# Other order of transfers, row sums and gate in a pipelined two-layer kernel, and query weights loaded first

### What does this kernel compute?

```python
def _L0_xattn_ref(hidden_states, encoder_states, ltor_mask, cross_mask, ...):
    ln_out = layernorm(hidden_states, ln1_s, ln1_b)
    q, k, v = jnp.split(ln_out @ w_qkv + b_qkv, 3, axis=-1)
    ctx = merge_heads(attention(split_heads(q), split_heads(k), split_heads(v), ltor_mask))
    x = hidden_states + ctx @ w_ao + b_ao
    ...
    mlp_out = gelu(layernorm(x, ln3_s, ln3_b) @ w1 + b1) @ w2 + b2
    return x + mlp_out

def _block(x, state, ...):
    xa = _ln(x, ln1_w, ln1_b)
    ...
    w = jnp.exp(-jnp.exp(time_decay + jnp.tanh(xw @ td_w1) @ td_w2)).reshape(b, l, h, s_)
    r = (xr @ Wr.T).reshape(b, l, h, s_)
    k = (xk @ Wk.T).reshape(b, l, h, s_)
    v = (xv @ Wv.T).reshape(b, l, h, s_)
    g = jax.nn.silu(xg @ Wg.T)
    def step(s, rkvw):
        r_t, k_t, v_t, w_t = rkvw
        a = k_t[..., :, None] * v_t[..., None, :]
        out = jnp.einsum('bhi,bhij->bhj', r_t, u * a + s)
        s = a + w_t[..., :, None] * s
        return (s, out)
    _, out = jax.lax.scan(step, s0, rkvw)
    og = out.reshape(b, l, h, s_)
    m = og.mean(-1, keepdims=True)
    va = ((og - m) ** 2).mean(-1, keepdims=True)
    og = ((og - m) / jnp.sqrt(va + 1e-05)).reshape(b, l, e) * gn_w + gn_b
    x1 = x + og * g @ Wo.T
    ...
    return x1 + rr * (kk @ Wfv.T)
```

### What was edited?

ScalarE's queue issues the scan's store in place of SyncE's. On SyncE the load of o comes ahead of s0 and v's parts, and Wg behind the parts. On TensorE both tiles of v stand ahead of the row sums of step 7 (of step 6 in rounds without stage f), and add_rows(a, 1) moves behind the two transposes; in rounds without stage f the first gate tile stands ahead of dev. ScalarE takes v ahead of the rows, and hT3 ahead of xcT, with begin(a, 3) last. At the start w_qkv comes in three parts, the query's first, ahead of the vectors, and ScalarE loads its Sqrt table early and waits for the vectors only after its first root.

```diff
--- before.py
+++ after.py
@@ -102,6 +102,7 @@
         meanvar = sb("meanvar", P, TT, 2)
         std = sb("std", P, TT)
         rstd = sb("rstd", P, TT)
+        warm = sb("warm", P, 1)
 
         S = psum("S", HPG, TT * SEQ)
         O = psum("O", 512)
@@ -137,7 +138,7 @@
 
         vectors_in = sem("vectors_in")
         self_mask_in = sem("self_mask_in")
-        w_qkv_in = sem("w_qkv_in")
+        w_qkv_in = [sem(f"w_{name}1_in") for name in "qkv"]
         weights_in = sem("weights_in")
         biases_in = sem("biases_in")
         consts_made = sem("consts_made")
@@ -265,6 +266,11 @@
                 sp.dma_start(x_new[:, :].rearrange("p (a n) -> p a n", a=TT),
                              T["x"][d, :, :].rearrange("(a p) n -> p a n", p=P)).then_inc(x_in.sem, 16)
 
+            def load_w_qkv(i):
+                sp.dma_start(w_qkv[:, :, i * DM:(i + 1) * DM],
+                             T["w_qkv"].rearrange("(c p) n -> p c n", p=P)[:, :, i * DM:(i + 1) * DM])\
+                    .then_inc(w_qkv_in[i], 16)
+
             def load_enc(d):
                 sp.dma_start(enc[:, :].rearrange("p (a n) -> p a n", a=TT),
                              T["enc"][d, :, :].rearrange("(a p) n -> p a n", p=P)).then_inc(enc_in.sem, 16)
@@ -352,11 +358,13 @@
             x_out.prime(sp)
             load_x(0)
             with nc.allow_non_contiguous_dma(reason="channel vectors, once"):
+                load_w_qkv(0)
                 for name, i in vi.items():
                     sp.dma_start(vec[:, i, :], T[name].rearrange("(c p) -> p c", p=P)).then_inc(vectors_in, 16)
-            sp.dma_start(w_qkv[:, :, :], T["w_qkv"].rearrange("(c p) n -> p c n", p=P)).then_inc(w_qkv_in, 16)
             sp.dma_start(mask[:, 0, :].rearrange("p (a k) -> p a k", a=TT),
                          T["mask_self"].rearrange("(a p) k -> p a k", p=P)).then_inc(self_mask_in, 16)
+            load_w_qkv(1)
+            load_w_qkv(2)
             load_enc(0)
             for i, name in enumerate(("b_ao", "b_co")):
                 sp.dma_start(bias_all[:, i, :], T[name].rearrange("(a n) -> a n", a=1).to_broadcast([P, DM]))\
@@ -757,12 +765,14 @@
 
             first = Filler(Turn(-1, ("next",), ()))
             first.hidden_self(0)
-            pe.wait_ge(w_qkv_in, 16)
+            pe.wait_ge(w_qkv_in[0], 16)
             first.self_q(0)
+            pe.wait_ge(w_qkv_in[1], 16)
             first.self_k(0)
             scores((0, 0, 0))
             first.self_q(1)
             first.self_k(1)
+            pe.wait_ge(w_qkv_in[2], 16)
             for k in range(TT):
                 first.self_v(k)
             run_iterations(pe, iteration)
@@ -1019,8 +1029,8 @@
 
         @block.scalar
         def _(act):
-            act.wait_ge(vectors_in, 16 * N_VECTOR_DMAS)
             act.wait_ge(consts_made, 2)
+            nc.scalar.activation(warm[:, :], eps_col[:, :], ACT.Sqrt, bias=eps_col[:, :])
 
             def root(d, st):
                 act.wait_ge(var_made[st].sem, var_made[st].at(d, 1))
@@ -1173,6 +1183,7 @@
                 softmax(7)
 
             root(0, "next")
+            act.wait_ge(vectors_in, 16 * N_VECTOR_DMAS)
             hidden_self(0)
             self_k(0, 0)
             for j in range(HPG):
@@ -1508,15 +1519,6 @@
                 sp.dma_start(W[name][:, :, :], T[name].rearrange("(c p) n -> p c n", p=P))\
                     .then_inc(shared_in[name].sem, 16)
 
-            def store_scan(s):
-
-                sp.wait_ge(osum_made.sem, osum_made.at(s, 2))
-                alone(sp)
-                by_tile = o_dram[s, :, :].rearrange("(h u j) (e t) -> j e h u t", h=N_HEADS, j=JCOLS, e=2)
-                for m in range(JMOD):
-                    sp.dma_start(by_tile[m // 2, m % 2, :, :, :], osum[m * N_HEADS:(m + 1) * N_HEADS, :, :])\
-                        .then_inc(o_out.sem, 16)
-
             def body(t):
                 l, f, a, s, d = t.stages()
 
@@ -1575,9 +1577,10 @@
                     alone(sp)
                     load_rows(a, ws, w_dram, w_in)
                 if s is not None:
-                    store_scan(s)
-                if a is not None:
-                    load_shared("Wg", (a, "v", 1))
+                    sp.wait_ge(o_out.sem, o_out.at(s, 1))
+                    alone(sp)
+                    sp.dma_start(o[:, :, :], o_dram[s, :, :].rearrange("(c p) t -> p c t", p=P)).then_inc(o_in.sem, 16)
+                if a is not None:
                     sp.wait_ge(begun.sem, begun.at(a, 0))
                     alone(sp)
                     sp.dma_start(s0[:, :, :].rearrange("p i j -> p (i j)"),
@@ -1587,10 +1590,8 @@
                     alone(sp)
                     load_part(a, 0)
                     load_part(a, 1)
-                if s is not None:
-                    sp.wait_ge(o_out.sem, o_out.at(s, 1))
-                    alone(sp)
-                    sp.dma_start(o[:, :, :], o_dram[s, :, :].rearrange("(c p) t -> p c t", p=P)).then_inc(o_in.sem, 16)
+                    load_shared("Wg", (a, "v", 1))
+                if s is not None:
                     sp.wait_ge(out_out.sem, out_out.at(s, 0))
                     alone(sp)
                     sp.wait_ge(x3_out.sem, x3_out.at(s, 1))
@@ -1680,11 +1681,13 @@
                         .then_inc(sx_made.sem, 1)
                     for f_ in range(4):
                         add_xa(a, f_)
+                if a is not None and f is None:
+                    add_xa(a, 4)
                 if s is not None:
                     pool.wait_ge(o_in.sem, o_in.at(s, 2))
                     alone(pool)
                     nc.gpsimd.tensor_tensor(o[:, :, :], o[:, :, :], bv[:, :, :], ALU.add).then_inc(o_made.sem, 1)
-                if a is not None:
+                if a is not None and f is not None:
                     add_xa(a, 4)
                 if s is not None:
                     pool.wait_ge(rstd_made.sem, rstd_made.at(s, 1))
@@ -1908,34 +1911,44 @@
                     pe.wait_ge(*emptied(a, "td1", 0))
                     by_halves(a, "td2", DECAY_RANK, lambda rows, cg: td_w2[rows, cg * P:(cg + 1) * P],
                               lambda rows: tdt[rows, :])
-                if s is not None:
+                if s is not None and (f is not None or a is None):
                     add_rows(s, 6)
                 if f is not None:
                     ff1(t, f, 4)
                 if a is not None:
                     pe.wait_ge(mix_made.sem, mix_made.at(a, 3))
-                    project_T(a, "v", loaded("Wv", a), mixed[:, 0, :, :], (0,))
-                if s is not None:
+                    project_T(a, "v", loaded("Wv", a), mixed[:, 0, :, :])
+                    if s is not None and f is None:
+                        add_rows(s, 6)
+                if s is not None and f is not None:
                     add_rows(s, 7)
                 if a is not None:
-                    project_T(a, "v", W["Wv"], mixed[:, 0, :, :], (1,))
                     pe.wait_ge(mix_made.sem, mix_made.at(a, 4))
                     project_T(a, "r", W["Wr"], mixed[:, 1, :, :])
                     by_halves(a, "mix4", MIX_RANK, lambda rows, cg: maa_w2[rows, 1, cg * P:(cg + 1) * P],
                               lambda rows: t1[rows, 1, :])
+                if s is not None and f is None:
+                    add_rows(s, 7)
                 if f is not None:
                     ff1(t, f, 5)
+
+                def gate(tiles):
+                    pe.wait_ge(mix_made.sem, mix_made.at(a, 5))
+                    project_T(a, "g", loaded("Wg", a), mixed[:, 0, :, :], tiles)
+
+                if a is not None and f is None:
+                    gate((0,))
                 if s is not None:
                     pe.wait_ge(o_made.sem, o_made.at(s, 1))
                     by_group(s, "dev", lambda cg: dev_head[:, :], lambda cg: o[:, cg, :])
                 if a is not None:
-                    pe.wait_ge(mix_made.sem, mix_made.at(a, 5))
-                    project_T(a, "g", loaded("Wg", a), mixed[:, 0, :, :], (0,))
+                    gate((0,) if f is not None else (1,))
                 if s is not None:
                     pe.wait_ge(sq_made.sem, sq_made.at(s, 1))
                     by_group(s, "var", lambda cg: mean_head[:, :], lambda cg: sq[:, cg, :])
                 if a is not None:
-                    project_T(a, "g", W["Wg"], mixed[:, 0, :, :], (1,))
+                    if f is not None:
+                        gate((1,))
                     pe.wait_ge(rk_made.sem, rk_made.at(a, 1))
                     by_group(a, "bonus", lambda cg: u_head[:, cg, :], lambda cg: mixed[:, 1, cg, :])
                 if f is not None:
@@ -1948,9 +1961,6 @@
                 if f is not None:
                     ff2(t, f, 3)
                     ff1(t, f, 6)
-                if a is not None:
-                    add_rows(a, 1)
-                if f is not None:
                     ff1(t, f, 7)
                 if s is not None:
```

(41 more changed lines are left out.)

### What does the profiler show before the change?

The page is one execution under the profiler, slowest core; times in us unless marked ns, Lnnn a source line. Parts: engine busy times, 40 slices in busy tenths (PEclk is TensorE's granted clock), DMA queues, the critical chain, the costliest instruction groups (busy, mean ns, idle before and its releaser), DMA issues.

```text
span 2200.1 us, 28694 instructions
## 1 busy us (share of the span) xinstructions
PE 1916.8 (87%) x11012; PEld 1306.9 (59%) x11012; DVE 1445.2 (66%) x2431; ACT 865.2 (39%) x2022; POOL 524.9 (24%) x242
## 2 busy tenths in 40 slices
PE   5789999999999997988799899899798998976625
PEld 4566666666666664655656567557566575645313
DVE  3366666667666451279579578678777787795852
ACT  2466676666666652211332332323322322322111
POOL 2233343333433221103212112112221212021000
PEclk9799999999999999998999999999999999988858
DMA  7000000000001215444544545536547346334120
GB/s 202 25 1 25 11 35 25 11 25 11 34 25 49 73 48 189 139 155 152 194 153 157 172 141 181 183 110 206 173 132 217 129 140 206 115 115 137 56 96 29
DMA packets 156399, 235.29 MB, mean 107 GB/s; under 512 B 25240, under 2 KB 73112, under 8 KB 156264
## 3 DMA queue, kind: packets, MB, share of 16 engines
q1 hardware_dynamic: 139368, 216.67, 30.3%
q10 hardware_dynamic: 16896, 16.80, 2.4%
HBM read 191.48 MB, written 41.96 MB: 106 GB/s over the span
## 4 chain that ended last, share of the span: by engine, by line
PE 37%; DVE 10%; DMA 5%; POOL 3%; ACT 3%; issue 2%; SPq 1%; POOLq 0%; DVEq 0%; ACTq 0%
PE b_f_bank L1745 8%; PE b_c_bank L1778 7%; PE b_f_bank L1735 6%; PE b_a_bank L1768 6%; DVE b_ring L2004 4%; DMA b_v_all<-b_vT 3%; DMA b_o<-b_o_all 3%; PE b_c_bank L1768 2%; DVE b_ring L1993 2%; PE b_y_bank L1828 2%; PE b_a_bank L1801 2%; POOL b_o L1686 1%; DVE b_ring L2011 1%; POOL b_mixed L1660 1%; PE b_a_bank L1867 1%
## 5 line engine op out<-in xcount | busy, mean ns | idle before, releaser
L401 POOL TENSOR_TENSOR a_prob<-a_prob,a_rowinv 128x1024 f32<-128x1024 f32 x128 | 242.3, 1893 | 508.5 <-DVE a_rowinv L854 508.4
L1086 ACT ACTIVATE a_prob<-a_score,a_low 128x256 f32<-128x256 f32 x512 | 253.6, 497 | 228.0 <-DVE a_low L846 228.0
L2004 DVE TENSOR_TENSOR_SCAN b_ring<-b_ws,b_ring 128x1028 f32<-128x1028 f32 x128 | 331.3, 2629 | 3.0
L1745 PE MATMUL b_f_bank<-k_w_early 128*128 128x512 f32 x448 | 203.0, 604 | 10.9 <-ACT k_hT_early L2240 10.9
L1735 PE MATMUL b_f_bank<-k_hT_early,k_w_early 128*128 128x256 f32 x896 | 208.4, 386 | 0.9 <-ACTq L57 0.9
L846 DVE CUSTOM_DVE_ANT_0 a_score<-a_score,a_fill 128x256 f32<-128x256 f32 x512 | 196.7, 448 | 4.8 <-DVE a_score L833 0.2
L1660 POOL TENSOR_TENSOR b_mixed<-b_mixed,b_xaT 128x1024 f32<-128x1024 f32 x40 | 123.2, 3098 | 313.0 <-DVE b_mixed L2021 313.0
L1768 PE MATMUL b_a_bank<-b_mixed,b_shared 128*128 128x256 f32 x768 | 186.2, 400 | 11.7 <-issue 4.9
L1735 PEld LDWEIGHTS b_f_bank<-k_hT_early,k_w_early 128*128 128x128 f32 x896 | 168.4, 192 | 38.4 <-issue 17.4
L1993 DVE TENSOR_TENSOR b_ring<-b_ks,b_vs 128x2048 f32<-128x2048 f32 x64 | 169.9, 2655 | 26.0 <-issue 23.7
L833 DVE SCALAR_TENSOR_TENSOR a_score<-a_S,a_mask 128x1024 f32<-128x1024 f32 x128 | 150.8, 1220 | 49.4 <-PE a_S L595 49.4
(11 more groups left out here) (163 smaller groups left out, 2973.7 us busy)
## 6 DMA issues: line engine op xcount, KB each, us to landing
k_w_early<-in_w_dram SPq DMA_DIRECT2D x64, 1024.0 KB, 5.4
b_vs<-b_v_all SPq DMA_DIRECT2D x32, 512.0 KB, 4.8
b_shared<-in_Wv_dram SPq DMA_DIRECT2D x8, 1024.0 KB, 6.5
b_shared<-in_Wk_dram SPq DMA_DIRECT2D x8, 1024.0 KB, 5.1
b_shared<-in_Wg_dram SPq DMA_DIRECT2D x8, 1024.0 KB, 6.1
b_shared<-in_Wo_dram SPq DMA_DIRECT2D x8, 1024.0 KB, 6.0
b_shared<-in_Wfk_dram SPq DMA_DIRECT2D x8, 1024.0 KB, 5.1
b_shared<-in_Wfv_dram SPq DMA_DIRECT2D x8, 1024.0 KB, 5.2
```

The costliest lines, as they stand in the source:

```text
L401: nc.gpsimd.tensor_tensor(two, two, inv.to_broadcast([P, 2 * TT, SEQ]), ALU.mult)\
L1086: last = nc.scalar.activation(prob[:, slot, a * SEQ:(a + 1) * SEQ], score[:, j, a * SEQ:(a + 1) * SEQ], ACT.Exp, bias=low[:, head, a:a + 1 ...
L1745: last = nc.tensor.matmul(bank[:, :], f1T(quarter, cg)[:, at * P:(at + 1) * P], w2[:, cg, :], start=(cg == 0), stop=(cg == CG - 1))
L2004: last = nc.vector.tensor_tensor_scan(x_, flat(ws[:, :, :]), x_, 0.0, ALU.mult, ALU.add)
```

### How fast was the old version?

| | before |
|---|---|
| median of 3 executions | 2198.49 us (2194.95 to 2201.25) |
| profiled execution: own time | 2201.88 us |
| profiled execution: span | 2200.1 us |
| granted TensorE clock, mean of the span | 0.939 |
| PE busy | 1916.8 us (87%) |
| DVE busy | 1445.2 us (66%) |
| ACT busy | 865.2 us (39%) |
| POOL busy | 524.9 us (24%) |
| of the chain that ended last: PE | 37% |
| of it: DVE | 10% |
| of it: DMA | 5% (v's store 3%, load of o 3%) |

### What happened to the run time?

The kernel now needs 2.5% less time.

| | before | after |
|---|---|---|
| median of 4 executions in the same session | 2197.39 us | 2143.70 us |
| ratio after to before | | 0.9754, 95% interval 0.9734 to 0.9775 |
| profiled execution: span | 2200.1 us | 2144.5 us |
| granted TensorE clock, mean | 0.939 | 0.948 |

The kernel is 2.5% faster. From the page of the kernel after: the span, TensorE's busy time and the engines' shares of the chain that ended last.

What follows compares the result with a forecast made beforehand. The prediction took TensorE's order of work, idle ahead of dev, as the bound in full rounds; gains of 42, 9, 4 and 4 us less 3 gave 56, less 6 for new waits: 2148 us, between 2125 and 2174.

Steps and rivals of the forecast that it cites:

- TensorE stands idle 9 us ahead of dev, because o comes late: Recurrent block's full rounds: dev waits 9.17 us for the bonus addition, which waits for o's load, asked for only at 1224.10.
- The addition of the bonus takes 4.04 us: Full rounds: o lands at 1224, its bonus addition takes 4.04 us, so dev starts at 1228 in place of 1235.28.
- The gate gains 7 us in each of six rounds, 42 us, and hT3 first another 9: Gate at 1232 in place of 1239.39, six rounds; 2.11 us gap ahead of late feed-forward products goes in five rounds.
- ScalarE takes v first, so the rows' store starts 2.5 us later: Full rounds: the scan's store starts some 2.5 us later, at about 1214, and has landed at 1219.5.
- Wg becomes the next wait, 6 us taken off in total with VectorE's steps: Whole kernel: 6 us taken off the summed gain for Wg or VectorE's steps becoming the next wait.
- The round with stages a, s and d but not f gains 4 us by its earlier o: Round with asd: it gains about 4 us by its earlier o.
- Round lfa loses 3 us by its late Wg: First round: Wg arrives late and there is no o to gain, a loss of 3 us.
- The start gains 4 us: Start of the kernel: the first projection no longer waits 5.15 us for its weights, a gain of 4 us.
- The way to the other side: Every round: Wg lands after 1239, gate and all behind wait, 3 us more in eight rounds, 2215 us; slower 0.03.

### Why was the prediction right on the total, and where its steps were off?

The main cause of the measured gain of 2.5% is SyncE's order: the load of o right behind the store of the scan's rows, no longer behind Wg, v's store and v's parts. The kernel before with nothing but the transfers changed took 0.9675 of its time, a larger gain than that of the whole change (0.9754). Two kernels with all else changed and Wg first on SyncE, one with o behind v's parts and one with o ahead of them, took 0.9847 and 0.9701: the place of o alone is worth 32 us there. ScalarE's queue for the store adds nothing clear of the noise: with the store issued by SyncE just ahead of o, the kernel took 0.9726. The parts don't add up: the transfers alone bring 71 us and all else without the early o some 34, against 54 together, in part because the new order of the row sums costs some 25 us once o is early.

**TensorE stands idle 9 us ahead of dev, because o comes late.** Right. The wait of 9.17 us fell to 0.26 us in a middle round, and with SyncE's order put back it was 9.72 us. The store-to-load time was forecast as 5.5 us and measured as 4.82; the load as 4 to 4.5 us and measured as 3.9.

**The addition of the bonus takes 4.04 us.** It took 2.35 us. Before, a scan step of VectorE's (from 1230.79) was under way when it began at 1231.18; now it begins 0.10 us ahead of VectorE's product of k and r, and it is this product that takes 3.33 us, where it took 1.21 us. The Trainium skill states, in "SBUF — State Buffer", section "SBUF: two separate sides", that VectorE, in an instruction with two inputs in SBUF, and GpSimd share one pair of ports as an exclusive lock, held for a whole instruction; by that the wait goes to whoever comes second, and these durations agree with it.

**The gate gains 7 us in each of six rounds, 42 us, and hT3 first another 9.** About right in size, but of other terms, so the match of the sum is in part luck. Counted from v's first tile of a middle round, the gate starts 8.2 us earlier (26.38 us in place of 34.58): dev starts 10.3 us earlier, 8.9 by its own wait and 1.3 by a wait ahead of the row sums that the forecast didn't count, and 2.1 us go back between dev and gate, where a wait of 4.23 us for Wg stands in place of 0.34 us and dev's matmuls take 1.99 us in place of 3.78. The six rounds gained 52.05 us together, hT3 with them. The transfers alone gained 55.3 us in these rounds, where 42 were forecast. The gap of 2.11 us went, and came back in all five rounds when hT3 was put behind xcT again, for 0.9790; that is about 8 us over the whole change, with intervals that overlap, and 2.9 us a round by the traces.

**ScalarE takes v first, so the rows' store starts 2.5 us later.** The delay was seen (2.1 us measured), but the step that failed is that it was taken as given: the time with the new order of v and the row sums was never compared with the time without it. With the order of row sums, gate and bonus put back, the kernel took 0.9638, some 25 us less, of which the trace places 21 in the rounds that the order touches. A second pair of kernels, both with hT3 behind xcT and with the transfers changed, agrees: 151.2 us a round with the new order and 148.3 with the old one, where the first pair had 148.3 and 145.7. The change thus contains a loss of about 1%, which the total hides. Why it costs that is read from two traces, and no run isolates it. In the third full round the later store of the rows puts off the load of o by 1.95 us, counted from v's first tile. Wg goes out only 0.4 us later, but now o, v's parts and Wg go out within 2.27 us, and Wg takes 10.2 us to land in place of 9.1. So the gate started at 26.00 us with the new order and at 24.57 us with the old one, and its matmuls took 5.38 us and 3.69 us. In the first of the four full rounds the old order did no better (26.74 us against 26.38).

**Wg becomes the next wait, 6 us taken off in total with VectorE's steps.** The direction was right, the size and the place were not. The gate waits 4.0 to 4.5 us in the full rounds, some 3.2 of them for Wg alone in a middle round, 4.30 in round lfa and 16.88 in the round without stage f, where dev stands behind it on TensorE. Loading Wg ahead of o gave nothing back in the full rounds: dev then waited 3.5 to 4.3 us, and a round took 148.6 us in place of 148.3. There Wg went out ahead of the rows' store as well; Wg between the store and o was not run. Only the last rounds profit, 279.6 us in place of 291.0, and with them the whole kernel (0.9701).

**The round with stages a, s and d but not f gains 4 us by its earlier o.** This failed as a step: dev starts there 113.3 us after the late feed-forward products of the round before, where it was 112.9, because the gate ahead of it waits for Wg. The last three rounds gained 5.4 us together all the same.

**Round lfa loses 3 us by its late Wg.** It lost 2.7 us (111.15 us up to its late feed-forward products in place of 108.45), but the runs speak against Wg as its cause, and the match is luck. The gate did wait 4.30 us in place of 1.25. Yet with Wg loaded first the wait was 1.25 us again and the stretch took 111.3 and 112.5 us in two kernels. What goes with the loss is add_rows(a, 1) behind the transposes: TensorE then waits 2.50 us for VectorE ahead of the next feed-forward product, whose matmuls take 5.38 us in place of 3.72. The three kernels with add_rows(a, 1) in its old place, one of them with a wait of 3.19 us for Wg, took 106.5 to 108.5 us; four of the five with it moved took 111.1 to 112.5. The fifth took 108.2 us in spite of the wait of 2.50 us, so the size isn't certain.

**The start gains 4 us.** The first projection started 3.92 us earlier, but the lead doesn't last: 4.1 us at the first scores, 2.4 us at 155 us, and 0.9 us where the recurrent block's first long feed-forward group starts. The stretch from 100 to 200 us ran at a granted clock of 0.93 in place of 0.95, as the windows of the kernel before and of the one after show (columns: stretch, its length, busy us with instructions of TensorE, its weight loads, VectorE, ScalarE and GpSimd, granted clock, DMA share, GB/s):

```profile
100.00:200.00 100.00, 93.05 (x599) 66.05 (x597) 62.23 (x199) 63.56 (x174) 34.19 (x18) 0.95 0.08 27
```

```profile
100.00:200.00 100.00, 93.10 (x604) 65.83 (x603) 63.91 (x202) 62.39 (x174) 34.57 (x18) 0.93 0.08 27
```

Kernels with this same start reached the later mark at 856.3 to 860.8 us, and with the old start at 860.4 and 863.5. No run changed the start alone, so what it is worth in the end stays open within that scatter.

**The way to the other side: Wg lands later than the gate's old start in every round, 3 us more in each of eight rounds, for 2215 us.** It didn't come: the gate does wait for Wg, but it starts 26.38 us after v's first tile, where it started at 34.58. The 2215 also isn't what its terms give: eight times 3 us on 2198 is 2222 us, and what takes off the other 7 isn't said.

The 56 us of the sum, less 6 for new waits, came out at 54 us, by terms that offset each other: the transfers brought more than forecast, and the new order of the row sums, not priced, took about 25 us back. That the total was met so closely is luck.

### What carries over to other kernels?

Ask of an in-order transfer queue which result each entry waits for and what stands behind it: a load moved ahead makes all that follows wait for its own cause, so whatever delays that cause (here row sums put behind a projection, some 25 us) must be priced anew after the move. Weights moved behind the load turn into the next wait, and where other work stands behind their user on the same engine, that work waits too; look at each kind of round by itself, since TensorE stood 16.88 us in the short round where it stood 4 in the full ones. When a change has several parts, undo each one alone, as a total that matches the forecast can hide a part that loses 1%, and a term that matches can have another cause than the one it was forecast for.

### What did the runs show of the hardware?

An idle gap of some microseconds can cost more than itself, as the granted clock falls. From the windows of the kernel before, the gap ahead of dev and the stretch after it:

```profile
1226.00:1235.00 9.00, 0.11 (x1) 0.00 (x0) 6.50 (x3) 0.84 (x2) 3.82 (x1) 0.73 1.00 366
1235.00:1240.00 5.00, 4.39 (x10) 3.04 (x11) 4.97 (x2) 1.50 (x3) 4.34 (x2) 0.50 0.05 17
```

and of the kernel after, the gap ahead of the gate and the stretch after it:

```profile
1216.00:1223.00 7.00, 2.51 (x11) 1.59 (x10) 6.87 (x3) 4.29 (x7) 3.74 (x2) 0.95 0.98 362
1223.00:1229.00 6.00, 6.00 (x22) 5.08 (x23) 5.75 (x3) 0.00 (x0) 0.00 (x0) 0.77 0.78 276
```

After 9 us almost idle, TensorE ran 5 us at a granted clock of 0.50, the lower of its two levels (1.2 GHz of 2.4), and dev's 8 matmuls took 3.78 us; after the change they took 1.99 us. After the shorter gap a part of the 6 us was at the lower level (0.77 on average), and the gate's 16 matmuls took 5.07 us, where with a wait of 1.55 us they took 3.69. The length of the gap alone doesn't decide it. In the first full round of the kernel with only the transfers changed, the gate waited 3.65 us, and its 16 matmuls took 3.69 us at a granted clock of 1.00. In the same round of the changed kernel with the row sums put back it waited 3.73 us, and they took 6.61 us, with 0.58 over the 7 us from the gate's start. The Trainium skill puts it so in "TensorE: Matmul & The Clock Gate", section "Part 1: The HAM clock gate (the "warmup" mystery)": "the default state is throttled, and activity releases the throttle"; these windows agree.

Which queue issued the store did not matter. With the store on SyncE in place of ScalarE its pieces landed in 2.5 us (2.6 on ScalarE), and o in 4.0 us (3.9). The Trainium skill states in "DMA: Bandwidth & Descriptors", section "Issuing engines are not separate DMA queues", that DMAs of all issuing engines run on the same 16 DMA engines and that another issuer saves only the time of issuing; the run with the store on SyncE agrees.
